# Warp, attention and routed experts in one kernel: the strips of batch 1 taken together ahead of the taps of batch 0

### What is the reference?

```python
x = x + attention(rigid_transform(x, shift, angle))   # 16 heads, causal, softmax
x = x + experts(reaction_diffusion(x))                # 8 experts, the top 2 of each row

# rigid_transform: four bilinear taps of each output point
out = gather(iy0, ix0) * (wy0 * wx0) + gather(iy0, ix1) * (wy0 * wx1) \
    + gather(iy1, ix0) * (wy1 * wx0) + gather(iy1, ix1) * (wy1 * wx1)
```

### What does the change do?

Each engine's order of stages is changed in one place. Before, strips 1 to 4 of batch 1 alternated with the four pairs of taps of batch 0 (strip 1, pair 0, strip 2, pair 1, and so on). Now a loop takes strips 1 to 4, and a second loop behind it takes the four pairs. The work and its buffers are the same.

```diff
             yield "rows", 1
             yield strip_stage(1, 0, JB)
-            with eng.Fori(0, SB // 4) as it:
+            with eng.Fori(0, JB // 2) as it:
                 for i in range(2):
                     n = JB + 1 + i
                     yield "strip", 1, it * 2 + (i + 1), it * 2 + n, n % 2, it + n // 2
-                    yield "taps", 0, it * 2 + i
+            with eng.Fori(0, SB // 2) as it:
+                yield "taps", 0, it
             yield "project", 0
```

### Where does the old version spend its time?

The page is one execution under the profiler, slowest core; times in us unless marked ns, Lnnn a source line. Parts: engine busy times, 40 slices in busy tenths (PEclk is TensorE's granted clock), DMA queues, the critical chain, the costliest instruction groups (busy, mean ns, idle before and its releaser), DMA issues.

```text
span 1079.9 us, 14509 instructions
## 1 busy us (share of the span) xinstructions
PE 725.5 (67%) x4027; PEld 440.2 (41%) x4028; DVE 546.6 (51%) x1095; ACT 357.2 (33%) x915; POOL 215.9 (20%) x234
## 2 busy tenths in 40 slices
PE   0341121820328199999999995824999999999992
PEld 0230111410114034444445441612766767667672
DVE  5273566574877077778777850551333233333330
ACT  0123333312222056666565563100222232232320
POOL 1113454241521000000110004232112121121121
PEclk9875555855568599999999998756999999999997
DMA  9898786898525705768930233841122212222123
GB/s 313 242 293 316 266 299 231 297 194 223 202 90 145 90 1 91 173 189 204 199 142 2 79 129 107 262 167 55 30 34 34 35 29 34 34 30 36 32 29 88
DMA packets 90171, 147.01 MB, mean 136 GB/s; under 512 B 10145, under 2 KB 63970, under 8 KB 88674
## 3 DMA queue, kind: packets, MB, share of 16 engines
q1 hardware_dynamic: 66720, 77.94, 28.0%
q0 software_dynamic: 16784, 63.25, 20.3%
q10 hardware_dynamic: 6610, 5.18, 1.6%
HBM read 97.60 MB, written 50.64 MB: 137 GB/s over the span
## 4 chain that ended last, share of the span: by engine, by line
PE 54%; DVE 16%; DMA 11%; issue 7%; ACT 4%; POOL 3%; SPq 2%; another core or an unknown queue 1%; POOLq 0%; ACTq 0%; DVEq 0%
PE psum L1196 13%; PE psum L1180 13%; PE psum L1119 6%; DMA arena<-table,tap_col 5%; PE psum L958 5%; PE psum L1133 4%; PE psum L1188 3%; DVE arena L1494 3%; DVE arena L1435 2%; POOL arena L750 2%; PE psum L971 2%; PE psum L1082 2%; ACT arena L892 2%; DVE arena L1437 2%; DMA table<-arena 2%
## 5 line engine op out<-in xcount | busy, mean ns | idle before, releaser
L892 ACT ACTIVATE arena<-psum 128x512 f32<-128x512 f32 (+3 forms) x384 | 170.4, 490 | 156.0 <-PE psum L1138 93.4
L1494 DVE TENSOR_REDUCE arena<-psum 128x2 f32<-128x1024 f32 (+3 forms) x168 | 155.1, 954 | 72.2 <-PE psum L964 61.2
L939 ACT ACTIVATE arena<-psum,b_cols 128x128 f32<-128x128 f32 x312 | 84.7, 383 | 262.6 <-PE psum L1188 262.6
L1196 PE MATMUL psum<-arena 128*128 x624 | 142.8, 382 | 3.1 <-ACT arena L939 3.1
L1180 PE MATMUL psum<-arena 128*128 x312 | 142.3, 599 | 0.8 <-DVE arena L1665 0.7
L1133 PE MATMUL psum<-arena 99*128 99x512 bf16 (+3 forms) x384 | 109.6, 331 | 40.0 <-DMA arena<-arena 26.2
L1008 PE MATMUL psum<-cst,arena 128*128 128x128 f32 x32 | 10.9, 445 | 171.3 <-DVE arena L1441 171.3
L1196 PEld LDWEIGHTS psum<-arena 128*128 128x128 f32 x624 | 116.7, 192 | 18.3 <-issue 3.8
L958 PE MATMUL psum<-arena 96*128 96x512 bf16 (+4 forms) x384 | 109.1, 354 | 13.8 <-DVE arena L1494 12.0
L809 POOL DMA_INDIRECT results<-arena,home x39 | 60.7, 1555 | 269.6 <-DVE arena L1684 203.4
L1673 DVE COPY arena<-psum 128x1024 f32<-128x1024 f32 x39 | 47.7, 1223 | 101.4 <-PE psum L1180 101.4
(11 more groups left out here) (171 smaller groups left out, 924.5 us busy)
## 6 DMA issues: line engine op xcount, KB each, us to landing
pairs_x<-zeros SPq DMA_DIRECT2D x4, 4160.0 KB, 21.3
arena<-L_ffn_W SPq DMA_DIRECT2D x16, 1024.0 KB
arena<-qk_parts SPq DMA_DIRECT2D x96, 128.0 KB
table<-arena SPq DMA_DIRECT2D x20, 384.0 KB
qk_parts<-arena SPq DMA_DIRECT2D x16, 384.0 KB, 2.6
arena<-pairs_x SPq DMA_DIRECT2D x39, 130.0 KB, 2.1
padded<-arena SPq DMA_DIRECT2D x2, 1600.0 KB, 9.8
table<-arena SPq DMA_DIRECT2D x10, 240.0 KB
```

What stands on the lines that cost most here:

```text
L892: nc.scalar.activation(probs[at % 2][h][:, q0:512], banks[turn % SCORE_BANKS][:, q0:512], ACT.Exp, scale=DH ** -0.5).then_inc(exp_done, 1)
L939: ins = nc.scalar.activation(hidden_t[:, f], banks[3 + f // 4][:, (f % 4) * P:(f % 4 + 1) * P], ACT.Relu, bias=b1_cols[:, bass.ds(e, 1), f])
L1196: ins = t_.matmul(banks[5][:, 0:D], hidden_t[:, f], w2_all[:, bass.ds(e, 1), f].squeeze(1), start=f == 0, stop=f == FC - 1)
L1494: v.reduce_max(part[:, 2 * pair:2 * pair + 2, qb], psum[:, at:at + 2, 0:keys], AX_X).then_inc(max_read, 1)
```

### What were the times without the change?

| | |
|---|---|
| time, median of 3 | 1081.56 us (1081.3 to 1083.5) |
| profiled execution, its own time | 1081.69 us |
| span of the profile | 1079.9 us |
| PE busy | 725.5 us (67%) |
| DVE busy | 546.6 us (51%) |
| ACT busy | 357.2 us (33%) |
| POOL busy | 215.9 us (20%) |

### What was expected?

The prediction took a chain waiting on batch 0's gather-latency-bound pairs, with moved strips sharing the DMA engines ahead of the first pair. It summed 1081.6 + 15 - 4 to about 1092 us, 8 in 10 between 1083 and 1102.

### Faster or slower?

New time over old: 1.0217, so slower.

The changed kernel takes 1105.63 us (median of 8; 1101.35 to 1108.89) against 1081.43 us (median of 8; 1078.28 to 1084.41): 24.2 us more, a ratio of 1.0217 with a 95% interval of 1.0194 to 1.0239. The forecast was 1092 us with a range up to 1102, about 10.5 us more than before. The direction was right, the size more than twice too small, and the time lies outside the range.

A forecast was written before the change was run, and what follows sets the result against it.

The forecast's parts named there:

- the strips ride almost free in the alternation: Batch 0 pairs alternating with batch 1 strips: strips fit in the gather wait; removing them returns only about 4 us.
- three strips move, and the tap gathers leave near 90 instead of near 82: Ahead of pair 0: strip 1's gather is already issued, so three strips move; first tap gathers leave about 90, not behind 81.73.
- the first pair is mixed about 15 us later, because the bytes of three strips come first: Pair 0 of batch 0: three strips' 6.7 MB cost about 20 us of full DMA engines, perhaps 5 us filling gaps.
- the pairs behind it return 4 us: Batch 0 pairs after the first: without strips beside them they get back 3.4 + 0.8 = 4 us.
- the sum's 15 - 4 = 11 us: Whole kernel: first pair mixed 15 us later, less 4 us returned by later pairs, added to 1081.6 us.
- The 27.1 us that the forecast put down to a strip: First of three alternating stretches of batch 0, 27.1 us, set against 23.7 us for a batch 1 pair without strip.
- what lies behind batch 0 only shifts: After batch 0's last mix: projection, batch 1 taps and attention wait in a chain and shift; nothing behind changes length.

### Why the direction was right and the size was wrong

**The main cause.** The change puts three strips, which nothing needs before the taps of batch 1, ahead of the first pair of taps of batch 0 (pair 0), on which the whole chain waits. The pair's hats (its interpolation weights, made by ScalarE) start 23.0 us later (119.78 against 96.75), its mixes end 22.2 us later (136.2 against 114.0), and the last mix of batch 0 starts 23.3 us later (212.20 against 188.86); the time rose by 24.2 us. It has two parts, shown by a kernel in which GpSimd kept the changed order and all other engines did pair 0 before the last strip: it took 1094.92 us against 1080.09. So about 9.4 of the 24.2 us are program order on the engines that use the data, and about 14.8 us (10.4 to 19.9 by its interval) remain with two strips and all three strip gathers still ahead. That remainder is mostly later data: there the first gather of pair 0 left 12.1 us later than before (96.24 against 84.12).

**Forecast: the strips ride almost free in the alternation.** Right. With three of the strips left out altogether, the kernel took 1080.08 us, against 1080.09 us with them in the alternation (ratio 0.9976 to 1.0025, so up to 2.6 us could hide).

**Forecast: three strips move, and the tap gathers leave near 90 instead of near 82.** Right for the strips, short for the gathers. The third strip gather left at 90.48 and the copy that opens the tap gathers started at 92.26, but the first gather from the table left at 97.30, 13.2 us later than the 84.12 before.

**Forecast: the first pair is mixed about 15 us later, because the bytes of three strips come first.** This is the step that failed. The term of 15 us was sized for the data alone, and for the data it was about right: with pair 0 let past the last strip, its mixes ended 13.0 us later than before (127.0 against 114.0). The changed kernel lost 22.2 us there. Missing was a wait that the forecast never asked about: the hats of pair 0 stand, on ScalarE, behind the copy of the last strip, that copy waits for the store of the strip two before, and the store is slowed by pair 0's own gathers. The data was there at 108.40 and 116.91 in the kernel that could use it; in the changed kernel the engine stood at the copy until 118.66. Putting pair 0's gathers early while the other engines kept the changed order gave 1108.15 us, no better: its hats still stood behind the last strip's copy until 121.13, though that copy waited there for its own late strip and not for a store. Holding the gathers back until the last strip was turned let the two late copies start at 99.40 and 102.36 instead of 106.97 and 118.66, and still took 1104.85 us (against 1084.09), since the data then came late: the hats waited for it until 120.31. The Trainium skill, "DMA: Bandwidth & Descriptors", section "Issuing engines are not separate DMA queues", says that transfers started by ScalarE, SyncE or GpSimd run on the same 16 DMA engines and interleave. The trace agrees: from 104 to 112 us the gathers and the stores together hold these engines (rows below).

**Forecast: the pairs behind it return 4 us.** Wrong for this kernel, and the second term of the sum that failed. The three stretches from the end of one pair's mixes to the end of the next took 76.4 us, against 75.3 us with strips between them. So the sum's 15 - 4 = 11 us was 22.2 + 1.1 = 23.3 us. With the three strips left out they took 71.0 us, so the 4 us exist, but only there. In that kernel the mixes of pair 0's two blocks start at 100.45 and 109.69; in the changed kernel both blocks had waited, and their mixes run back to back (123.33 and 129.71), after which VectorE is idle for 13 us until the next data. The seven traced kernels (the two compared and five variants) have 21 such stretches between pairs of batch 0. The nine behind a pair with less than 1 us from the end of its first mix to the start of its second take 25.0 to 27.8 us, the other twelve 22.6 to 25.7 us. Whether a strip stands beside the pair says less: with pair 0 let past the last strip, the one stretch with a strip took 24.3 us and the two without took 27.4 and 25.1 us. The 27.1 us that the forecast put down to a strip is itself behind such a close pair (0.8 us between its mixes). That the bunching causes the longer stretch is still a reading of the traces; no run changes it alone.

**Forecast: what lies behind batch 0 only shifts.** Right: 23.3 of 24.2 us were lost by then. From there to the end the traces have 891.8 us against 890.6 us, and the rest is within the spread of the runs.

### What carries over to other kernels?

Before moving work ahead of a critical stage, look in each engine's program order for what the critical instructions will stand behind, and what that waits for; counting the bytes or the busy time ahead of them gives only part of the price. The three strips that fitted in the latency of another loop cost nothing measurable where they were, and 24.2 us when they were collected in a loop of their own ahead of it. If such work has to move, let the critical consumers pass it: passing the last strip alone brought back about 9.4 of the 24.2 us here.

### What did the runs show of the hardware that was not expected?

The slowed store has a sharp signature. DMA queues of the changed kernel between 104 and 112 us: packets, MB, share of the engines. q0 carries GpSimd's gathers, q1 SyncE's stores.

```profile
q0 software_dynamic: 575, 3.00, 90.3%
q1 hardware_dynamic: 577, 0.29, 12.1%
```

The two queues move the same number of packets, 575 and 577, but 3.00 MB against 0.29 MB: a gather packet is 5.2 KB on average (3.00 MB / 575), a store packet 0.5 KB. The kernel before shows the same from 96 to 100 us:

```profile
q0 software_dynamic: 290, 1.51, 91.1%
q1 hardware_dynamic: 290, 0.14, 12.1%
```

In both stretches the queues moved packet for packet, so the store with small packets got a tenth of the gathers' bytes; with the gathers held back, the same store queue moved 2.02 MB from 100 to 108 us. In steps of 2 us the counts stay within 3% of each other from 92 to 104 us in the kernel before and from 104 to 114 us in the changed one. The Trainium skill, "DMA: Bandwidth & Descriptors", section "Queues, rings and completion order", says that each DMA engine serves its queue rows in turn and changes over only after a packet. The equal counts agree with it.
